# Routing in groups of tokens into regions per expert, and expert weights brought by DMA, in a fused mixture-of-experts and scan block

**Profile.** The page is one execution under the profiler, slowest core; times in us unless marked ns, Lnnn a source line. Parts: engine busy times, 40 slices in busy tenths (PEclk is TensorE's granted clock), DMA queues, the critical chain, the costliest instruction groups (busy, mean ns, idle before and its releaser), DMA issues. The chain is left out here.

```text
span 771.3 us, 17192 instructions
## 1 busy us (share of the span) xinstructions
PE 684.4 (89%) x5813; PEld 517.4 (67%) x5813; DVE 620.4 (80%) x2787; ACT 277.9 (36%) x973; POOL 309.7 (40%) x340
## 2 busy tenths in 40 slices
PE   8777999479999999999999999999999875977774
PEld 7757999446666667666666666667565665876663
DVE  6595666229999999999999999999999567665562
ACT  3314666143321114634344543314161231444342
POOL 0027770573342263234542441122040004787775
PEclk9567999778999999999999999999795776799997
DMA  9702331110000010000320000400000431322221
GB/s 277 184 29 58 84 76 40 42 28 1 2 1 3 1 28 2 2 2 2 58 27 1 2 2 2 56 1 2 1 2 1 56 54 9 84 61 68 63 70 29
DMA packets 40423, 29.15 MB, mean 38 GB/s; under 512 B 9038, under 2 KB 36402, under 8 KB 40337
## 3 DMA queue, kind: packets, MB, share of 16 engines
q1 hardware_dynamic: 34464, 16.13, 10.0%
q0 software_dynamic: 5392, 11.90, 6.2%
q10 hardware_dynamic: 480, 0.04, 0.0%
HBM read 17.08 MB, written 11.42 MB: 37 GB/s over the span
## 5 line engine op out<-in xcount | busy, mean ns | idle before, releaser
L1344 DVE CUSTOM_DVE_ANT_0 sc_state<-sc_scaled,bank 128x128 f32<-128x128 f32 x1024 | 246.9, 283 | 20.9 <-PE bank L1008 19.8
L1336 DVE TENSOR_TENSOR sc_scaled<-sc_state,bank 128x128 f32<-128x128 f32 x1024 | 244.5, 280 | 0.0
L1008 PE MATMUL bank<-sc_xd,sc_wb 32*128 32x256 f32 x1024 | 187.4, 422 | 4.9 <-DVE sc_state L1344 4.4
L1008 PEld LDWEIGHTS bank<-sc_xd,sc_wb 32*128 32x128 f32 x1024 | 112.2, 192 | 71.0 <-issue 45.2
L649 ACT ACTIVATE e_hidden<-bank,e_weights 128x128 f32<-128x128 f32 x312 | 89.0, 368 | 97.2 <-PE bank L615 97.2
L706 POOL DMA_INDIRECT e_rows<-tokens,take_from x78 | 85.8, 1100 | 34.2 <-issue 18.3
L664 DVE COPY e_weights<-tables 128x1156 f32 x78 | 62.2, 798 | 35.1 <-issue 35.0
L1023 PE MATMUL bank<-sc_state,sc_cm 128*32 128x128 f32 x2048 | 86.2, 288 | 0.0
L615 PE MATMUL bank<-e_xt,e_weights 128*128 128x128 f32 x624 | 85.7, 282 | 0.0
L1006 PE MATMUL bank<-in_t,ident 128*128 128x256 f32 x256 | 83.8, 410 | 0.9 <-issue 0.4
L624 PE MATMUL bank<-e_weights,e_hidden 128*128 128x128 f32 x624 | 83.5, 277 | 0.7 <-ACT e_hidden L649 0.7
(11 more groups left out here) (243 smaller groups left out, 803.4 us busy)
## 6 DMA issues: line engine op xcount, KB each, us to landing
tokens<-xn SPq DMA_DIRECT2D x8, 512.0 KB, 7.7
ffn_out<-e_outs SPq DMA_DIRECT2D x39, 64.0 KB, 1.5
x<-L_attn_x SPq DMA_DIRECT2D x4, 512.0 KB, 6.5
tables<-L_ffn_W SPq DMA_DIRECT2D x1, 2048.0 KB, 8.8
tables<-L_ffn_W SPq DMA_DIRECT2D x8, 256.0 KB, 7.5
tokens<-x SPq DMA_DIRECT2D x4, 512.0 KB
e_rows<-tokens,take_from POOLq DMA_INDIRECT x78, 2.9
out<-e_outs,give_to POOLq DMA_INDIRECT x39, 2.5
```

Source lines behind the costliest of these rows:

```text
L1008: last = pe.matmul(u_bank[pair % 4][:, h * 256:(h + 1) * 256], wb[rows, m, h, a, :], xd[rows, m, :, :].rearrange("p i d -> p (i d)"), star ...
L1336: dve.tensor_tensor(scaled[:, h, :], state[:, old, h, :], decay[:, h, :], ALU.mult).then_inc(steps, 1)
L1344: dve._custom_dve(ADD_CLIP, out=state[:, new, h, :], in0=scaled[:, h, :], in1=u_bank[pair % 4][:, at:at + D], s0=10.0, s1=-10.0).then_inc( ...
```

**Old kernel.**

| what | before |
|---|---|
| median of 3 runs | 768.85 us (768.45 to 773.26) |
| the profiled execution: time, span | 773.4 us, 771.3 us |
| busy in the span: TensorE, VectorE, ScalarE, GpSimd | 684.4, 620.4, 277.9, 309.7 us |
| first row gather of the second expert layer | 652.74 us after the start of the span |
| mean busy share of the 16 DMA engines, window 660 to 771 us | 0.23, at 61 GB/s |

**Task.**

```python
x = x + 0.5 * ffn(layernorm(x))            # first expert layer
x = x + attn(layernorm(x))                 # projections, convolution, scan over 512 steps
x = x + 0.5 * ffn(layernorm(x))            # second expert layer, same weights

def ffn(x):                                # 8 experts, 128 -> 512 -> 128
    logits = x @ Wr
    expert = argmax(softmax(logits)); p_max = max(softmax(logits))
    return p_max * (gelu(x @ W1[expert] + b1[expert]) @ W2[expert] + b2[expert])

def attn(x):
    xz = x @ in_w.T + in_b;  xa, z = xz[..., :128], xz[..., 128:]
    xc = silu(conv(xa) + conv_b)
    B, C = xc @ B_w.T + B_b, xc @ C_w.T + C_b
    for t in range(512):
        s = clip(s * A + B[:, t, None, :] * xc[:, t, :, None], -10, 10)   # 8 x 128 x 32
        y[:, t] = sum(C[:, t, None, :] * s, -1)
    h = (y * silu(z)) @ out_w.T + out_b + x
    return layernorm(h) * ln_w + ln_b
```

**Patch.** The second expert layer is rebuilt. `finish_attention`, the second `route` and the second `experts` become one stage, `tail`. Each of the four token groups is ranked by itself (`rank`, 15 VectorE instructions), and its rows, token, residual, gate and token number together, are scattered by GpSimd to a region per expert in DRAM. Three small tables (`table`, up to 16 VectorE instructions) tell which expert and which region rows a tile takes: the first 9 tiles come from groups 0 and 1, the next 8 once group 2 is there, the last 22 once group 3 is there; 8 DMAs fill up the ends of the regions. The ranks of groups 0 and 1 and the first table are made during the scan, one VectorE instruction a step. In `tail`, SyncE loads a tile's rows by a plain DMA (129 KB) and its first weight matrix with both biases by a DMA from the resident tables (322 KB, ring of five); the second weight matrix is read from the tables in place, by an address in a TensorE register. The scatter of results stays on GpSimd. The first expert layer keeps its way.

The diff, cut to its core:

```diff
-W2_AT, B1_AT, B2_AT = F, 2 * F, 2 * F + FC
+B1_AT, B2_AT, W2_AT = F, F + FC, F + FC + D
...
+SETS = ((0, 9), (9, 17), (17, USED))
...
+        T.row = sb("row", [P, NT, ROW])
+        T.xn, T.x = T.row[:, :, 0:D], T.row[:, :, D:2 * D]
...
+        T.tokens = dram("tokens", [TOK, D])
+        T.region = dram("region", [(RANKS * E + SPARE) * P, ROW])
...
-        finish_attention(nc, T)
-        route(nc, T, "r1_", T.logits[:], scatter=True)
-        experts(nc, T, "e1_", 1, out.rearrange("b l d -> (b l) d"))
+        tail(nc, T, out.rearrange("b l d -> (b l) d"))
...
+    def rank(self, dve, g, op, scores, inner, totals, counts_ready, scores_ready):
+
+        chain, T = self.chain, self.T
+        first = RANKED[g] - RANK_OPS
+        dve.wait_ge(chain, first + op) if first + op else None
+        over_e = lambda t: spread(t, [[1, GT], [0, E]])
+        best = self.p_best if g < 2 else self.best[:]
+        if op == 0:
+            dve.wait_ge(*scores_ready)
+            made = dve.tensor_reduce(best, scores, AX.X, ALU.max)
+        elif op == 1:
+            made = dve.tensor_tensor(self.shifted[:], scores, over_e(best), ALU.subtract)
+        elif op == 2:
+            made = dve.scalar_tensor_tensor(self.weighed[:], self.shifted[:], 0.0, spread(self.p_rank_e, [[0, GT], [1, E]]),
+                                            ALU.is_equal, ALU.mult)
+        elif op == 3:
+            made = dve.tensor_reduce(best, self.weighed[:], AX.X, ALU.max)
+        elif op == 4:
+            made = dve.tensor_tensor(self.pick[:].rearrange("p e j -> p j e"), self.weighed[:], over_e(best), ALU.is_equal)
+        elif op == 5:
+            dve.wait_ge(*counts_ready)
+            made = dve.tensor_tensor_scan(self.upto[:].rearrange("p e j -> p (e j)"), self.carry[:].rearrange("p e j -> p (e j)"), totals, 0.0, ALU.mult, ALU.add)
+        elif op == 6:
+            made = dve.tensor_tensor(self.base[:, g + 1, :], self.base[:, g, :], self.upto[:, :, GT - 1], ALU.add)
+        elif op == 7:
+            made = dve.tensor_tensor(self.p_upto, self.upto[:].rearrange("p e j -> p (e j)"), inner, ALU.add)
+        elif op == 8:
+            made = dve.tensor_tensor(self.p_upto, self.p_upto, spread(self.base[:, g, :], [[1, E], [0, GT]]), ALU.add)
+        elif op == 9:
+            made = dve.tensor_tensor(self.placed[:].rearrange("p e j -> p (e j)"), self.p_upto, self.pick[:].rearrange("p e j -> p (e j)"), ALU.mult)
+        elif op == 10:
+            made = dve.tensor_reduce(self.best[:], self.placed[:].rearrange("p e j -> p j e"), AX.X, ALU.add)
+        elif op == 11:
+            made = dve.tensor_copy(self.to[:, g, :], self.best[:])
+        elif op == 12:
+            dve.wait_ge(self.exps_made, g + 1)
+            made = dve.tensor_reduce(self.total[:], self.exps[:], AX.X, ALU.add)
+        elif op == 13:
+            made = dve.reciprocal(self.total[:], self.total[:])
+        else:
+            made = dve.tensor_scalar(T.row[:, TIME_GROUPS[g], GATE_AT], self.total[:], 0.5, None, ALU.mult)
...
+    def scatter(self, pool, g, landed, half):
+        for n in range(4 * half, 4 * half + 4):
+            j = TIME_GROUPS[g].start + n * (L // P)
+            pool.indirect_dma_start(self.T.region, bass.IndirectOffsetOnAxis(ap=self.to[:, g, n:n + 1], axis=0), self.T.row[:, j, :],
+                                    None).then_inc(landed, 16)
...
+    def table(self, dve, n, op):
...
+            made = dve.tensor_scalar(T.tile_expert[:, lo:hi], self.expert[:, lo:hi], float(E - 1), None, ALU.min)
...
+            made = dve.tensor_scalar(self.tile_row[:, lo:hi], self.p_row[:, 0:size], float(P), None, ALU.mult)
+        elif last:
+            made = dve.tensor_copy(self.pad_row[:], held)
...
+                    for g in range(2):
+                        for lo, hi, start in ((0, 5, (4 * g + 8) * CH + 12), (5, RANK_OPS, (4 * g + 9) * CH + 7)):
+                            if lo <= t - start + lo < hi:
+                                T.ranker.rank(dve, g, t - start + lo, T.logits[:], T.ranker.counted[:, 0:E * GT], T.ranker.counted[:, E * GT:],
+                                              (side_taken, side_no["counts", g] + 1), (side_taken, side_no["logits", g] + 1))
+                    start = 14 * CH + 8
+                    if 0 <= t - start < TABLE_OPS:
+                        T.ranker.table(dve, 0, t - start)
...
+        OUTS, AHEAD = 14, 5
...
+                def turn_in(i):
+                    pe.wait_ge(loaded[i % AHEAD], in_place(i))
+                    if i >= 1:
+                        pe.wait_ge(xt_made, i)
+                    pe.transpose(turn[:, 0:P], rows[i % OUTS][:, 0:D], T.ident[:]).then_inc(turned, 1)
+
+                def go_up(i):
+                    pe.wait_ge(xt_made, i + 1)
+                    if i >= 2:
+                        pe.wait_ge(h_made, i - 1)
+                    for c in range(FC):
+                        last = pe.matmul(up[i % 2][:, c * P:(c + 1) * P], weights[i % AHEAD][:, c * P:(c + 1) * P],
+                                         xt[i % AHEAD][:], start=True, stop=True)
+                    last.then_inc(up_made, 1)
+
+                def go_down(i):
+                    e = pe.value_load(T.tile_expert[0:1, i:i + 1], min_val=0, max_val=E - 1)
+                    pe.wait_ge(h_made, i + 1)
+                    if i >= 1:
+                        pe.wait_ge(out_made, i)
+                    for c in range(FC):
+                        last = pe.matmul(down[:, 0:D], hidden[i % 2][:, c, :], table[:, bass.ds(e * WROW + W2_AT + c * D, D)],
+                                         start=(c == 0), stop=(c == FC - 1))
+                    last.then_inc(down_made, 1)
+
+                def stages(first, end):
+                    for i in range(first, end):
+                        if i + 2 < USED:
+                            turn_in(i + 2)
+                        go_up(i)
+                        if i >= 1:
+                            go_down(i - 1)
...
+                turn_in(0)
+                turn_in(1)
+                stages(0, 6)
...
+                stages(6, 7)
+                pe.wait_ge(xt_taken, 2)
+                pe.wait_ge(K.chain, RANKED[2])
+                score(LAST_TILES)
+                stages(7, 8)
+                K.count(pe, 3, scores).then_inc(counted, 1)
+                stages(8, USED)
+                go_down(USED - 1)
...
+                def take_x(i):
+                    dve.wait_ge(turned, i + 1)
+                    dve.tensor_copy(xt[i % AHEAD][:], turn[:, 0:P]).then_inc(xt_made, 1)
+
+                def give_out(i):
+                    dve.wait_ge(down_made, i + 1)
+                    if i >= OUTS:
+                        dve.wait_ge(stored[i % OUTS], 16 * (i // OUTS))
+                    dve.tensor_tensor(sums[i % 2][:], down[:, 0:D], weights[i % AHEAD][:, B2_AT:B2_AT + D], ALU.add).then_inc(sum_made, 1)
+                    dve.wait_ge(sum_made, i + 1)
+                    row = rows[i % OUTS]
+                    dve.scalar_tensor_tensor(outs[i % OUTS][:], sums[i % 2][:], row[:, GATE_AT:GATE_AT + 1], row[:, D:2 * D],
+                                             ALU.mult, ALU.add).then_inc(out_made, 1)
+
+                def steps(first, end):
+                    for i in range(first, end):
+                        if i >= 2:
+                            give_out(i - 2)
+                        if i + 2 < USED:
+                            take_x(i + 2)
...
+                rank(2, 0, 5)
+                add(0)
+                add(1)
+                take_x(0)
+                take_x(1)
+                H.root(dve)
+                steps(0, 1)
+                dve.wait_ge(H.chain, H.ROOT_OPS)
+                H.normalize_dve(dve, range(4, GT))
+                rank(2, 5, RANK_OPS)
+                steps(1, 2)
+                expand(0)
+                steps(2, 3)
+                expand(1)
+                steps(3, 4)
+                N.root(dve)
+                dve.wait_ge(N.chain, N.ROOT_OPS)
+                N.normalize_dve(dve, range(4))
+                steps(4, 5)
+                table_of(1)
+                steps(5, 7)
+                rank(3, 0, 5)
+                steps(7, 8)
+                rank(3, 5, RANK_OPS)
+                steps(8, 9)
+                table_of(2)
+                steps(9, USED)
+                give_out(USED - 2)
+                give_out(USED - 1)
...
+                scatter(2)
+                give(0, 5)
+                pool.wait_ge(N.dve_normed, 4)
+                pool.wait_ge(N.act_normed, 4)
+                scatter(3)
+                give(5, USED)
...
+                def load(first, end):
+                    for i in range(first, end):
+                        if i >= AHEAD:
+                            sp.wait_ge(out_made, i - AHEAD + 1)
+                        if i >= OUTS:
+                            sp.wait_ge(stored[i % OUTS], 16 * (i // OUTS))
```

(147 more changed lines are left out.)

335 lines of the change are left out of this document (231 added, 104 removed).

**Estimate beforehand.** VectorE's work was taken to bound the first nine tiles, the five-buffer ring the other 30. Scan end 613 us, plus 36 for nine tiles (649), 99 for 30 tiles and 4 for the last store gave 752 us, range 724 to 774.

**After the run.** Run time went up by 4.8%.

The change made the kernel slower: 807.81 us median of 10 runs (801.52 to 811.65) against 769.85 us of the kernel before on the same chips, a ratio of 1.0476 with a 95% interval of 1.0433 to 1.0518. The profiled execution has a span of 807.1 us, 35.8 us more than the 771.3 us of before.

The account below looks back on a forecast made before the run.

Parts of the forecast that it names:

- the way of a load through the ring: Second expert layer: 451 KB load at 277 GB/s 1.7 us, landing 1.5 us, register reads 0.5 us, together 3.7 us.
- the first nine tiles: After the scan: VectorE's finishing, ranks, tables and nine tiles should fill about 36 us, to 649 us.
- The form of the ring: Five weight buffers: a load has two tile periods less 2.9 us, so the period is (2.9 + 3.7)/2 = 3.3 us.
- The landing: Part of a tile's load: 1.7 us for 451 KB plus 1.5 us as a small store takes to land.
- The other thirty tiles: Rest of the second expert layer: 30 tiles held by five weight buffers, 3.3 us each, 99 us.
- The scan: VectorE gains 46 small instructions of about 0.17 us, counted as 5 us; the scan ends at 613 instead of 608 us.
- the last stores: End of the kernel, after the last tile: 4 us for the last store.
- The rival: Tile loads land after 5 us, TensorE's register read adds 0.5 us; period 4.2 us, time 779 us; chance of slower 0.15.

**Why the prediction was wrong.**

A gain of 17 us was forecast, to 752 us within 724 to 774; the kernel took 807.81 us, 38 us more than before. Two steps of the prediction failed: the way of a load through the ring, taken as 3.7 us and measured as 4.6 us, and the first nine tiles, taken as 36 us and measured as 58.9 us. A third term, the pads, was left out.

**Main cause of the outcome.** The weights' way by DMA through a ring of only five buffers made the kernel slower. A buffer comes free when its tile is finished, and its successor's weights are there 4.6 us later; TensorE then stands still for most tiles, 46.4 us in all over the last thirty of 39, and the period is 4.0 us, while 2.2 us would do. With VectorE copying the weights again, and everything else of the change kept, the kernel took 744.50 us, 63.3 us less and 3.2% less than before the change. With the DMA kept and the ring nine deep instead of five, the same bytes and the same instructions, it took 753.98 us. In the first case TensorE waited 0.6 us for loads over the last thirty tiles; in the second the loads start earlier, and it waited 11.9 us. Some of either gain is an earlier end of the scan, which neither edit touches: counted from there to the end of the span it took 189.0 us after the change, 131.2 us with VectorE's copies and 144.2 us with nine buffers.

**The form of the ring was right, its size was not.** The prediction said that a load has two tile periods less 2.9 us until TensorE turns (transposes) its tile, so that the period is half of 2.9 us plus the load's way. With the measured way of 4.6 us that gives (2.9 + 4.6)/2 = 3.75 us; measured were 4.0 us. The rest fits TensorE's clock, though no run takes it apart: the granted clock was 0.85 in the mean over this stretch (0.98 where VectorE copies the weights). TensorE once stood still for 11.2 us, ahead of tile 17 (tiles are counted from 0). Right after that the granted clock was 0.50, the level of 1.2 GHz, from 707.3 to 711.3 us; from 740.6 to 743.0 us it was 1.00, the level of 2.4 GHz. A group of 8 matmuls took 1.71 us in the first place (start, duration, what), against 0.90 us in the second:

```profile
707.84 1.71 PE bank L1645 x8
```

The prediction had taken 3.7 us for the way. The landing was not the error: 2.5 us for the weights against 3.2 us assumed. The error was SyncE: the prediction allowed it 0.5 us, for register reads alone, and 1.8 to 2.1 us pass from the finished tile to the issue of the weight DMA. The chain of waits, followed from one finished tile to the next, shows why: each of the two loads (rows, weights) has its own read of a register, address arithmetic and issue, one after another, and all of them came after the wait. A register read took 0.27 us in most cases (0.26 to 0.65), so that the two reads came to about the 0.5 us allowed; the arithmetic, the issue of the row load and the steps between were put at nothing. Reading both registers ahead of the wait, with their address arithmetic, brought the way to 4.0 us and the period to 3.7 us, and the kernel to 788.74 us. The Trainium skill, page "DMA: Bandwidth & Descriptors", section "Latency and other measured facts", puts the floor of one register load at about 0.6 us. The trace does not agree: its median of 0.27 us lies under that floor, and the measurement decides.

**The first nine tiles: this step failed.** The prediction added up VectorE's work beside them, 36 us, and took that for the time. VectorE was indeed busy for 36.4 us, but the stretch took 58.9 us. It does not depend on the weights: with the ring nine deep it took 57.0 us, with VectorE's copies 59.3 us, with early register reads 56.4 us, with the pads on ScalarE 60.6 us. VectorE, TensorE and ScalarE each work in a fixed order, in which small instructions of the finishing stand between those of the tiles. In the kernel after, VectorE stood idle for 22.5 us of this stretch, about 19 of them waiting for TensorE: 5.6 us for turned tiles, 4.7 us for second products, 4.6 us for the scores of a token group. ScalarE waited 32.5 us for TensorE's first products. So the engines wait in turn for each other; no run changed the order, so that this is the cause is read from the waits and not shown by an experiment. A sum of one engine's work is a lower bound there, not a time. This cost 23 us of the forecast but is no loss against before: there the finishing and routing took 46 us (606.4 to 652.7) without any tile.

**The other thirty tiles** took 124.1 us instead of the 99 us forecast. Some 11 us of it is one gap that the prediction left out: SyncE issues the 8 DMAs that fill up the ends of the regions (the pads), 8.5 us, and waits for them, before it may load tile 17; TensorE stood still for 11.2 us. With the pads issued by ScalarE the gap was 3.1 us; how much of the time that saves is not settled (798.18 us, with an interval that overlaps). With nine buffers and the pads left on SyncE the gap was 5.4 us, so that it too hangs on the ring. The rest, about 14 us, is the period, 4.0 instead of 3.3 us in tiles 19 to 34.

**The scan** ended 11.7 us later than before, where 5 us were forecast. The 46 small instructions for ranks and the first table, which the change puts into the scan, were 10.6 us of VectorE's time, 0.23 us each and not 0.17, and none of it was absorbed by its waits: VectorE's idle time in the scan rose from 21.1 to 25.6 us. In the profiled executions of the four variants, which leave the scan as it is, its end lay between 611.3 and 614.8 us, so some of the 11.7 us is scatter between executions.

**The sum.** 752 us, plus 5 for the scan's end, 23 for the first nine tiles, 25 for the other thirty and 2 for the last stores, is 807 us, the span measured.

**The rival** named in the prediction was loads that land only after 5 us beside the scattered stores, and 0.5 us a tile for TensorE's own register read, which makes a period of 4.2 us. It came near the measured 4.0 us by chance: the weights landed in 2.5 us (at most 4.4), and in the chain TensorE's second group of matmuls follows the first without a gap, so that its register read does not show; what lengthened the way was the 2 us of SyncE. The rival ended at 779 us because it kept the 36 us and had no gap for the pads.

**What the change won.** The rest of the change does gain: from the scan's end to the end of the span it took 164.9 us before and 131.2 us with VectorE's copies kept in the new stage, while the scan ended 5.8 us later than before. Regrouping, tables and the second weight matrix read in place are together in this; no run takes them apart. The DMA of the weights took more back than that.

**What to carry to other kernels.**

Before a copy by an engine is replaced by a DMA into a ring, work out the loop: the periods that the ring gives, less the time from the tile's first use to its release, must exceed the whole way from release to landing, register reads and issues of the queue's engine included. Here five buffers gave two periods less 2.9 us, and a DMA of 2.5 us had a way of 4.6 us. VectorE's copy of 0.50 us, on an engine with time to spare, left a period of 2.2 us, with TensorE busy for 63.4 of 65.9 us; with the loads that waited for a release, TensorE stood waiting for 46.4 us over thirty tiles, the 11.2 us of the pads among them. Where several in-order engines interleave two jobs, the sum of one engine's work says only what the stretch cannot be shorter than: 36 us of work took 56 to 61 us with the weights by DMA.

**What was not expected of the hardware.**

A plain load with an address from a register costs SyncE far more than its issue: a tile's two loads took 2.4 us of its queue, of which the two issues were 0.35 and 0.51 us; the rest were two register reads (0.27 us median, up to 0.65 us), register arithmetic of 0.16 us each and steps between. With the ring nine deep that queue became the limit, at 2.5 us a tile in tiles 19 to 34.

A DMA from buffer to buffer of 322 KB landed in 2.5 us, only 1.0 us later than a 64 KB store did before the change (1.5 us). The Trainium skill, page "DMA: Bandwidth & Descriptors", section "Anatomy of one DMA", fits a DMA of GpSimd's path as 2.0 us plus the bytes over 436 GB/s. For 322 KB that is an estimate of 2.8 us. These DMAs are SyncE's, and they landed sooner than that by 0.3 us.
